# A state-space layer on eight cores: the SiLU gate in one ScalarE pass instead of tanh and a product

### What does this kernel compute?

```python
xz = x @ W_in                                  # 1024 -> 2 * 2048
x_branch, z_branch = jnp.split(xz, 2, axis=-1)
x_conv = silu(causal_conv(x_branch) + conv_b)
dt, Bm, Cm = ...                               # from x_conv
def step(h, inp):                              # 2048 channels, 16 states each
    dt_t, B_t, C_t, x_t = inp
    dA = jnp.exp(dt_t[:, :, None] * A[None])
    h = dA * h + (dt_t * x_t)[:, :, None] * B_t[:, None, :]
    y_t = jnp.sum(h * C_t[:, None, :], axis=-1)
    return (h, y_t)
y = y + x_conv * D_param
y = y * jax.nn.silu(z_branch)                  # the gate
return y @ W_out
```

### What was edited?

The tanh of half the gate's input, which VectorE turned into twice the SiLU by (tanh + 1) times the input, gives way to ScalarE's SiLU function, read from the same bank and written to the same tile. The stage `g` goes, and with it its place in the order. The bank is free for its next user after `zt`, and the factor 0.5 in `yg` becomes 1.0. The table loads remain the compiler's.

```diff
         if slot == 5 + 3 * jj:
             yield ("zt", c, p, jj)
-        if slot == 6 + 3 * jj:
-            yield ("g", c, p, jj)
...
-    ..., "zm": lambda c, p, jj: ("g", c, p, jj),
+    ..., "zm": lambda c, p, jj: ("zt", c, p, jj),
...
                         act.wait_ge(*after("zm", c, p, jj))
                         if c or p:
                             act.wait_ge(*after("yg", *pair_before(c, p), jj))
-                        act.activation(s_zg[jj][:, :], BANK[bank["zm", c, p, jj]][:, :], AF.Tanh, scale=s_konst[:, 2:3]).then_inc(sem[k], 1)
+                        act.activation(s_zg[jj][:, :], BANK[bank["zm", c, p, jj]][:, :], AF.Silu).then_inc(sem[k], 1)
...
-                    elif k == "g":
-                        _, c, p, jj = st
-                        v.wait_ge(*after("zt", c, p, jj))
-                        v.scalar_tensor_tensor(s_zg[jj][:, :], s_zg[jj][:, :], 1.0, BANK[bank["zm", c, p, jj]][:, :], ALU.add, ALU.mult).then_inc(sem[k], 1)
                     elif k == "yg":
                         _, c, p, jj = st
                         v.wait_ge(*after("zs", c, p, NST - 1))
-                        v.wait_ge(*after("g", c, p, jj))
+                        v.wait_ge(*after("zt", c, p, jj))
...
-                        v.scalar_tensor_tensor(tile(s_yg, 2 * p + jj), s_zg[jj][:, :], 0.5, tile(ps_y, jj), ALU.mult, ALU.mult).then_inc(sem[k], 1)
+                        v.scalar_tensor_tensor(tile(s_yg, 2 * p + jj), s_zg[jj][:, :], 1.0, tile(ps_y, jj), ALU.mult, ALU.mult).then_inc(sem[k], 1)
```

More of the change, by code:

```diff
@@ L273 @@
     "cv": lambda c, j: ("xc", c, j), "xd": lambda c, j: ("dl", c),
-    "dm": lambda c, p, jj: ("dh", c, p, jj), "dv": lambda c, p, jj: ("v", c, p, jj), "zm": lambda c, p, jj: ("g", c, p, jj),
+    "dm": lambda c, p, jj: ("dh", c, p, jj), "dv": lambda c, p, jj: ("v", c, p, jj), "zm": lambda c, p, jj: ("zt", c, p, jj),
 }
```

### Where does the old version spend its time?

One profiled execution on the slowest core, in us unless ns is written; L12 is line 12 of the kernel. 1 busy time (PEld: TensorE's weight loads), 2 busy tenths in 40 slices (PEclk: granted clock), 3 DMA queues, 4 the chain that ended last, 5 costly groups with the idle time before them and its releaser, 6 DMA issues.

```text
span 4276.3 us, 65699 instructions; the slowest of 8 cores (4195.4 to 4276.3 us)
## 1 busy us (share of the span) xinstructions
PE 3345.5 (78%) x11140; PEld 1392.0 (33%) x11140; DVE 3666.9 (86%) x4202; ACT 2741.6 (64%) x4829; POOL 3725.2 (87%) x2129
## 2 busy tenths in 40 slices
PE   1566888978988888878888789787888778887666
PEld 1222333333333333333333333333333333332222
DVE  3158989899999989889998999899898898989993
ACT  2356776677757776577756777577765777655552
POOL 5259899989998989988998899989899888989993
PEclk9799999999999999989999999999999999999999
DMA  9847687757677677777988677875778868789883
GB/s 251 288 127 175 156 218 184 185 171 209 181 192 204 159 202 187 184 181 154 223 182 186 166 212 183 190 198 162 201 183 186 176 154 216 174 183 189 158 176 101
DMA packets 402632, 791.85 MB, mean 185 GB/s; under 512 B 45360, under 2 KB 65072, under 8 KB 395312
## 3 DMA queue, kind: packets, MB, share of 16 engines
q1 hardware_dynamic: 402224, 787.65, 74.9%
HBM read 736.62 MB, written 50.86 MB: 184 GB/s over the span
## 4 chain that ended last, share of the span: by engine, by line
PE 30%; issue 20%; POOL 16%; DVE 13%; DMA 11%; ACT 8%; DVEq 1%; SPq 1%; POOLq 0%; ACTq 0%
PE ps_y L696 13%; POOL s_ring L898 10%; DVE s_ring L1054 6%; POOL s_ring L890 5%; ACT ps_e L838 4%; DMA s_winx<-win_t 3%; DMA s_ring<-bcr 3%; DVE s_ring L1043 2%; PE ps_b L651 2%; PE ps_a L651 2%; DMA s_w<-wlin_t 2%; PE ps_b L660 2%; PE ps_b L642 1%; DMA s_x<-x 1%; PE ps_a L660 1%
## 5 line engine op out<-in xcount | busy, mean ns | idle before, releaser
L898 POOL TENSOR_TENSOR s_ring<-s_ring 128x1024 f32<-128x1024 f32 x1024 | 2411.3, 2355 | 312.1 <-DVE s_ring L1054 233.6
L696 PE MATMUL ps_y<-s_ring,s_ident 128*128 128x512 f32 x4096 | 2018.0, 618 | 498.8 <-POOL s_ring L898 416.5
L1054 DVE TENSOR_TENSOR_SCAN s_ring<-ps_e,s_Hcar,s_ring 128x512 f32<-128x512 f32 x1792 | 2236.7, 1273 | 144.0 <-ACT ps_e L838 85.8
L838 ACT ACTIVATE ps_e<-s_dt,s_Abias,s_Aneg 128x512 f32<-128x512 f32 x2048 | 1578.9, 779 | 342.7 <-DVE s_ring L1054 341.6
L890 POOL TENSOR_TENSOR s_ring<-s_v,s_ring 128x512 f32<-128x512 f32 x1024 | 1302.6, 1272 | 57.4 <-DMA s_ring<-bcr 57.4
L696 PEld LDWEIGHTS ps_y<-s_ring,s_ident 128*128 128x128 f32 x4096 | 756.4, 195 | 1357.1 <-issue 1295.1
L1043 DVE TENSOR_TENSOR s_ring<-ps_v,s_ring 128x512 f32<-128x512 f32 x1024 | 690.4, 674 | 1.6 <-DMA s_ring<-bcr 1.6
L1054 DVE TENSOR_TENSOR_SCAN s_ring<-ps_e,s_ring 128x512 f32<-128x512 f32 x256 | 304.7, 1212 | 26.5 <-ACT ps_e L838 14.7
L847 ACT ACTIVATE ps_y<-s_xc,s_Db 128x512 f32<-128x512 f32 x128 | 83.3, 682 | 199.8 <-DVE s_yg L1069 199.7
L660 PE MATMUL ps_b<-s_xm,s_winx 128*128 128x512 bf16 x576 | 150.3, 408 | 76.9 <-DMA s_winx<-win_t 47.5
L729 ACT ACTIVATE s_xln<-s_x 128x1024 bf16<-128x1024 f32 x128 | 134.4, 1050 | 117.5 <-DVE s_x L1010 60.1
(11 more groups left out here) (158 smaller groups left out, 2828.1 us busy)
## 6 DMA issues: line engine op xcount, KB each, us to landing
s_ring<-bcr SPq DMA_DIRECT2D x2048, 256.0 KB, 5.5
s_w<-wlin_t SPq DMA_DIRECT2D x48, 1024.0 KB, 8.5
s_winx<-win_t SPq DMA_DIRECT2D x128, 256.0 KB, 5.6
s_winz<-win_t SPq DMA_DIRECT2D x128, 256.0 KB, 6.2
s_x<-x SPq DMA_DIRECT2D x32, 512.0 KB, 6.1
park<-s_x SPq DMA_DIRECT2D x32, 512.0 KB, 4.8
s_dg<-cdiag SPq DMA_DIRECT2D x128, 128.0 KB, 5.2
s_x<-park SPq DMA_DIRECT2D x32, 512.0 KB, 9.1
```

Source lines behind the costliest of these rows:

```text
L696: last = pe.matmul(tile(ps_y, jj), s_ident[:, :], Z(step_no(c, p, n))[:, jj, :], start=False, stop=False, skip_group_check=True)
L838: act.activation(DA(s, jj), tile(s_dt[p % 2], jj), AF.Exp, scale=s_Aneg[:, a:a + 1], bias=s_Abias[:, a:a + 1]).then_inc(sem[k], 1)
L898: pool.tensor_tensor(Z(s), H(s), both(CB(s)), ALU.mult).then_inc(sem[k], 1)
L1054: v.tensor_tensor_scan(H(s)[:, jj, :], DA(s, jj), U(s, jj), s_Hcar[:, a:a + 1] if c else 0.0, ALU.mult, ALU.add).then_inc(sem[k], 1)
```

### What were the times without the change?

| | |
|---|---|
| median of 3 runs | 4270.04 us (4269.62 to 4283.65) |
| profiled execution, its own time | 4277.88 us |
| its span, slowest core | 4276.3 us |
| GpSimd busy | 3725.2 us (87%) |
| VectorE busy | 3666.9 us (86%) |
| TensorE busy | 3345.5 us (78%) |
| ScalarE busy | 2741.6 us (64%) |
| GpSimd in a step | 2355 ns (`z`, L898) and 1272 ns (`up`, L890) |
| gate tanh (L858) waits for its matmul | 106.2 us in 46 waits and 72.2 us in 35 |
| table loads on ScalarE | 29 at L733, 21 at L820, 7 at L826, 1 at L702, 1 at L798; 1283 ns each |

### Did it help?

Change in run time: +3.5%.

The changed kernel is slower: its time is 1.0353 of the time before, 95% interval 1.0304 to 1.0402. Two of its six executions took 4418.61 and 4419.3 us, against 4270.04 us before, so the loss is about 150 us. The median of all six is 4503.22 us, because in the other four, the profiled one among them, the cores of one die ran at a lower clock; all rows of after are therefore those of core 2, on the die that was not disturbed, which is also the profiled core of before (span 4276.3 us before, 4401.1 us after, 124.8 us more). Core 2 had the longest span before; the four cores of its die have 158.7 us more on average. What they wait for differs little between them: the scans' wait for their exponential, over the whole span, is 90 to 115 us on the eight cores before and 359 to 366 us on these four after.

The account below looks back on a forecast made before the run. GpSimd, the busiest engine, was taken to lose time to late scans only where it has no backlog. Stalls of 192 us against 142 us saved gave +50 us, a third hidden left +30: 4300 us, 4245 to 4375 in 8 of 10.

Parts of the forecast that it names:

- the saving: On VectorE: 128 products, 87 us, and their 55.1 us of waits for the tanh go, at most about 142 us back.
- The direction: Whole kernel: slower, 4300 us forecast; slower by over 0.5% was given a chance of 0.56.
- the count: On ScalarE: one table load before and one after each of the 128 gates, 256 in all, 328 us together.
- The price of the loads: Scans on VectorE wait for exponentials made late by table loads: mean 1.5 us a gate, 192 us, about a third hidden.
- the stalls: VectorE's scans waiting for late exponentials: a mean of 1.5 us a gate, 192 us in all.
- the subtraction: On VectorE: 142 us of products and their waits taken off 192 us of waits for late exponentials, leaving +50 us.
- hidden third: GpSimd's backlog in the quiet stages hides about a third of VectorE's +50 us, which leaves +30 us.
- The rival of the other side: Exponentials have enough lead: 0.6 us a gate, 77 us, against 142 us saved: 4230 us; faster by over 0.5%: 0.20.
- the floor of 1 us: At each gate, the least a scan waits for its exponential: 1 us, from a trace case of 1.05 us.

### Why was the prediction wrong: the saving did not come back, the loads did cost?

The forecast was 4300 us, slower by 0.7%, with 4375 us as the upper end. The kernel took 1.0353 of the time before, about 4419 us.

**Main cause, shown.** The table loads around each gate. SiLU in place of tanh and nothing else in the kernel before, with the product still on VectorE, gave 1.0257 of its time, about 110 us more (4382.73 against 4270 us). With the product gone and tanh kept there was no loss, 0.9931. The path goes: two loads of 1283 ns on ScalarE, the next exponential 2.6 us later, the scan on VectorE waiting for it (100.5 us in all before, 363.3 us after), and GpSimd waiting for the scan (233.6 and 399.5 us). GpSimd does the same 3725 us of work in both kernels, so its idle time is the loss. Moving only the first load ahead of ScalarE's wait for the gate's matmul gave back 68 us; with both loads behind the gate and ahead of the exponential the kernel took 1.0311, nearly all of the loss.

**The direction and the count were right.** 256 loads around 128 gates were forecast and 256 are there; the sum over ScalarE rose by only 241, since 15 loads at the logarithm fell away.

**The price of the loads was near by luck.** The forecast put the stalls at 192 us (1.5 us a gate) and let GpSimd's backlog hide a third, which leaves 128 us. With the loads alone the kernel lost 110 us, but neither factor was met: VectorE's stalls grew by 128 us, 1.0 us a gate, and hardly any of it was hidden (on average over the eight cores the stalls grew by 125 us and the span by 120). With the product already out, the loads made the scans wait 167.4 us longer (195.9 to 363.3 us, 1.3 us a gate), and cost 4.2% (1.0353 / 0.9931), 180 us.

**The step that failed is the subtraction.** The forecast took 142 us off the stalls: the 128 products and their 55.1 us of waits, as if time saved on VectorE counted like time lost there. After its hidden third that is some 95 us at the end. With the product taken out and no loads the kernel gained 29 us, 0.9931 with an interval of 0.9882 to 0.998, and with the old sequence of banks as well 0.9978, whose interval, 0.993 to 1.0026, takes in no change at all. The trace says where the 142 us went: the scans' wait for exponentials grew from 100.5 to 195.9 us. VectorE got to the next scan sooner, and the exponential was not there. With the loads in, the saving was worth less still: products and waits took 371 us of VectorE with the product in place (213.2 + 70.5 + 87), and 363.3 us without it. At the end it was a loss: 1.0257 with the product in place and 1.0353 without it. The hidden third failed as well: on VectorE the change comes to 262.8 - 142 = 121 us more, where +50 was forecast, and this core's span grew by 124.8 us, no less.

**The rival of the other side fell.** It let the exponentials' lead absorb all but 0.6 us a gate of the loads, and ended at 4230 us. The loads raised VectorE's stalls by 1.0 us a gate with the product in place and 1.3 us without it; the whole change raised the scans' wait by 262.8 us, 2.05 us a gate, of which 95.4 us come with no load at all. In the example that the floor of 1 us was taken from, two loads and a scan that waited 1.05 us, VectorE had two scans and a product to run meanwhile, 3.0 us; two gates of the changed kernel with late matmuls made their scans wait 2.39 and 3.72 us.

**The other 40 us.** The loads alone cost 110 us, the whole change about 150 us, and the rest came with the product's removal, which by itself gains. The forecast had no term for this. A good part of it is the sequence of the two shared PSUM banks, which changed when the gate's bank came free one place earlier. In the sixth and the seventh pair of a chunk the next chunk's input matmul now takes the gate's bank and waits 2.51 us for the load and the SiLU, 14 times, 35.2 us; these two pairs are 4.6 us longer together than with the loads alone, 32 us over the 7 chunks. With the old sequence handed out again there was no such wait, the two pairs were 3.9 us shorter (27 us over 7 chunks), and the kernel took 1.0288. That ratio lies between 1.0257 and 1.0353 and its interval overlaps both, so the price of the banks rests on the traces, not on the total.

**What stays open.** With the old banks and the loads in, taking the product out lost some 15 us of mean core span (4364 to 4379 us, two and three executions), and without the loads it gained as much. No run shows why. TensorE's granted clock fell from 0.963 to 0.946 on this core and its matmuls took 76.3 us longer; no run tells whether that is a cause or comes of the longer waits.

**Against the Trainium skill.** "ScalarE: Activation LUTs", section "Table sets: the hidden batching unit", says that exp and tanh share a set and advises batching calls by set; this trace agrees, as no load stood between tanh and exp before, and two stood around each SiLU after. The same page, section "What ACT_TABLE_LOAD costs", gives 1283 ns for the load and a drain of about 1380 ns on top, 2.66 us for a switch. The loads here took 1283 ns each, but no drain of that length shows: a SiLU that started at 1733.46 us and took 0.60 us was followed by its load at 1734.07 us, and the exponential started at 1735.37 us. The measurement decides: two switches held up the exponential by 2.63 us, not by 5.3 us.

### What carries over to other kernels?

Time taken off an engine is worth something only if what it waits for next is already there: before counting a saving, look at what the next instruction of that engine depends on, and at how far ahead its producer is. A function from another table between functions of one set costs two loads, and most of the price falls on the instruction behind it, so the place to look at is how far ahead the engine is of what it feeds (at most three tiles here; no run changed that), not its busy share (64%). Where buffers are dealt out by when they come free, freeing one earlier gives the later ones to other users: look at who now stands behind a slow instruction. If the foreign function must be used, a tiny call of it ahead of the wait takes the first load off the chain: that alone gave back 68 us of 150.

### What did the runs show that was not expected?

- An engine that was busy for 64% of the span, with 342 us of idle time in front of its exponentials alone, had no room for 309 us more: 110 us or more came out at the end. The idle time lay at other places than the loads: in front of the exponentials 295.5 us of it were still there after the change.
- The banks' new sequence, a side effect of taking out one stage, made the next chunk's input matmul wait for the SiLU in two pairs of every chunk but the last, 35.2 us in all.
- Where only the steps run, the same loads cost nothing. In the last chunk, which has no next chunk to prepare, the pairs from the fourth to the seventh took 56.5 or 56.6 us each before and 56.5 us after (from the start of one `yg` to the next on core 2): GpSimd's 3.53 us a step hides the late scans there. In the chunks before, the pair ahead of the last (the seventh) mostly took about 58.0 us before and 64.0 us after.
- The Trainium skill's "ScalarE: Activation LUTs", section "What ACT_TABLE_LOAD costs", says that a pointer operand adds about 93 ns to an ACTIVATE. Here the tanh with its scale from a tile took 687 ns (median), and the SiLU, and the tanh without that operand, 597 ns: the trace agrees, and the 90 ns had nothing to do with the function.
